# A graph-attention kernel: scatterings without bounds checks but for the last groups, type picks read from TensorE's sums, counting partly with signs, and only the ends of blocks cleared

## The chip, the cores and the metric

One core of one Trainium2 chip runs the whole program. The metric is the device time of one execution in microseconds; a profiled execution gives the trace besides. The core's engines are TensorE (PE; its weight loads are listed apart as PEld), VectorE (DVE), ScalarE (ACT), GpSimd (POOL) and SyncE (SP). Each runs its own instruction list in order and waits for the others on semaphores.

## What is computed

Two graph layers over 6,250 nodes of 128 features and 206,250 edges, which include the self edges. Cut to what matters here:

```python
edge_index = stack([src, dst])
h = maximum(layernorm(x), 0)
x = x + L0(h, edge_attr_128, edge_index, ...)   # softmax over the edges of a source node
h = maximum(layernorm(x), 0)
x = x + L1(h, edge_index, edge_type_4, ...)     # 4 types; softmax over the edges of a (type, target) pair

# L0: scores = ((h Wq)[src] . ((h Wk)[dst] + edges Wek)) Wexp,  values = (h Wv)[dst] + edges Wev
#     out = (values of self edges - segment_sum(softmax(scores) * values, src)) Wout + bout
# L1: x_rel[r] = h W[r];  alpha = leaky(attn[type] . [x_rel[type, src], x_rel[type, dst]])
#     out = segment_sum(softmax(alpha over (type, dst)) * x_rel[type, src], dst)
```

## The kernel before

Nodes are cut into 49 windows of 128 (`WINDOWS`). The edges, as they come, are 403 groups (`IN_GROUPS`) of 512, that is 4 tiles (`TILES`) of 128 edges. Sorted by source window, with each window's run of edges filled up to whole tiles, they are 415 groups (`GROUPS`). The stages follow one another, each a block that all engines enter and leave together:

1. **Setting up and counting** (`one_hots_of`, lines 341 to 353, and the block to line 471). For each group VectorE builds one-hot rows in bf16: of the low digits of both keys (line 348, 1024 columns), of the source window (line 350, 196 columns) and of the 196 keys of target window and type (line 352, 784 columns). TensorE multiplies them (line 450: eight matmuls a group, four of 49 and four of 196 columns), so that `ps_count` adds up how many edges each node and key has. Eight groups of slots are in turn (`COUNT_SLOTS`): VectorE may be eight groups ahead. After every eight groups TensorE turns one window of `h` and projects it to q, k and v (lines 457 and 466); ScalarE rectifies and copies for that (lines 412 to 425). Meanwhile POOL writes zeros over all of `by_src`, 83 DMAs of 1360 KB (line 401).
2. **Sorting** (lines 474 to 598). VectorE works out, first for the sources and then for the targets, where each key's run starts; TensorE helps with sums. It also lists the tiles of `by_dst` to clear (`clear2`, line 560). SP and ScalarE have nothing to do here.
3. **First scattering**. For each of the 403 groups TensorE and ScalarE look up the place of every edge, VectorE masks and picks, and POOL scatters the 512 rows of 544 bytes into `by_src` with four indirect DMAs (line 701), each with a bounds check. A slot of `rows` is free again when its four DMAs have landed.
4. **Fetching**. For each of the 415 groups POOL gathers rows of `kv_table` with four indirect DMAs (line 919, without a bounds check); VectorE picks from `ps_pick`, a PSUM tile, at line 974.
5. **Softmax** and **first weighted sums**, in which ScalarE clears the listed tiles of `by_dst` (line 645, 102 DMAs in a loop that loads each tile's number into a register).
6. **Second scattering** (lines 1626 to 1737). For each of the 415 groups TensorE spreads the key of source and type over the partitions (line 1681, into `ps_pick`), ScalarE copies that to `sources` in SBUF (line 1706), VectorE compares `sources` with the four types (`choose`, four times line 1727), TensorE fetches the features (line 1692), ScalarE keeps them (lines 1709 and 1714), and POOL scatters with four indirect DMAs (line 1666), bounds checked. Padding rows get a place beyond the table (line 1733) and are dropped by the check.
7. **Second softmax** and **second weighted sums**.

## Time and profile before

| | us |
|---|---|
| median of 3 runs | 9234.03 (9226.04 to 9235.82) |
| the profiled execution's own time | 9237.02 |
| its span, first to last instruction | 9234.7 |
| setting up and counting | 0 to 587 |
| sorting | 587 to 619 |
| first scattering, POOL's first to last indirect DMA | 642 to 2741 |
| fetching, likewise | 2758 to 4838 |
| second scattering, likewise | 6042 to 8231 |

Over the span PE is busy for 82%, DVE 66%, POOL 59% and ACT 46%. A shared figure like that says little here, because the stages have different limits; the rows further down are read by stage. A busy PE is not a PE at its peak: its matmuls are pipelined and their ends are modelled. What an engine waited for stands in brackets in a timeline; "issue" means that the profile shows nothing that it waited for.

### The profile page before, as it was taken

What the parts mean: (1) busy time and instruction counts of PE and PEld (TensorE: products, weight loads), DVE (VectorE), ACT (ScalarE), POOL (GpSimd) and SP (SyncE); (2) the same over time, 40 slices, a digit from 0 to 9 for tenths busy, and PEclk for the clock granted to TensorE, in tenths of its full rate; (3) what the DMA queues carried; (4) which work ended last, traced back from release to release, by engine and by line L of the source; (5) the groups of instructions that cost most, each with busy time, mean ns of one, the idle gap of its engine ahead of it and who ended that gap; (6) DMA issues with size and microseconds to landing.
All of it is one profiled execution on the core that took longest, in us unless ns stands there. A gap on an engine that the chain in (4) does not pass through costs nothing. (4 is left out here: it accounts for less than half of the span.)

```text
span 9234.7 us, 235694 instructions
## 1 busy us (share of the span) xinstructions
PE 7541.1 (82%) x63857; PEld 6752.2 (73%) x63858; DVE 6122.6 (66%) x11420; ACT 4250.0 (46%) x13592; POOL 5470.5 (59%) x5734
## 2 busy tenths in 40 slices
PE   6999999999979999999990188988888888830598
PEld 4669999999968888888880177687777777730477
DVE  9989989998965555555547699743333333316899
ACT  0127777777753333333330699622222222210798
POOL 1127777777777777777771222467777777772000
PEclk8889999999989999999995599899999999975799
DMA  6853333333338888888884277322222222254688
GB/s 184 253 147 102 101 103 105 105 104 105 105 105 216 219 220 218 219 219 219 219 198 113 108 230 229 96 52 58 58 58 58 58 58 58 58 47 28 172 225 211
DMA packets 2007469, 1256.88 MB, mean 136 GB/s; under 512 B 915094, under 2 KB 1812971, under 8 KB 2006352
## 3 DMA queue, kind: packets, MB, share of 16 engines
q1 hardware_dynamic: 1323810, 560.82, 24.3%
q0 software_dynamic: 218688, 558.73, 19.7%
q10 hardware_dynamic: 464878, 136.17, 6.5%
q8 instruction: 48, 0.79, 0.0%
q14 instruction: 45, 0.37, 0.0%
HBM read 751.42 MB, written 507.05 MB: 136 GB/s over the span
## 5 line engine op out<-in xcount | busy, mean ns | idle before, releaser
L1666 POOL DMA_INDIRECT by_dst<-sb x1660 | 1683.4, 1014 | 528.1 <-issue 505.5
L701 POOL DMA_INDIRECT by_src<-sb x1612 | 1609.2, 998 | 544.0 <-issue 460.1
L1692 PE MATMUL ps<-sb 128*128 x13280 | 1601.2, 279 | 367.0 <-ACT sb L1714 366.4
L919 POOL DMA_INDIRECT sb<-kv_table,sb x1660 | 1573.9, 948 | 522.4 <-issue 458.6
L1692 PEld LDWEIGHTS ps<-sb 128*128 128x128 f32 x13280 | 1526.1, 190 | 456.2 <-issue 456.2
L1403 PE MATMUL ps<-sb 128*128 128x128 f32 x7488 | 1085.3, 288 | 340.9 <-DVE sb L1377 195.4
L1403 PEld LDWEIGHTS ps<-sb 128*128 128x128 f32 x7488 | 909.9, 192 | 516.1 <-DVE sb L1377 419.3
L796 PE MATMUL ps<-sb 128*128 128x49 f32 (+1 forms) x6448 | 1265.1, 311 | 0.0
L980 DVE TENSOR_TENSOR sb<-sb,ps 128x1024 f32<-128x1024 f32 x415 | 506.7, 1221 | 1005.4 <-DMA sb<-kv_table,sb 995.3
L796 PEld LDWEIGHTS ps<-sb 128*128 128x128 f32 x6448 | 1023.6, 201 | 8.6 <-issue 1.8
L1727 DVE TENSOR_SCALAR sb<-sb 128x512 f32<-128x512 f32 x1660 | 695.3, 482 | 432.7 <-ACT sb L1706 353.9
L1010 PE MATMUL ps<-sb 128*128 128x256 f32 x3320 | 817.6, 389 | 120.0 <-DVE sb L980 113.9
L726 ACT ACTIVATE sb<-ps 128x245 f32<-128x245 f32 x1612 | 599.1, 372 | 517.2 <-PE ps L780 468.9
L1709 ACT ACTIVATE sb<-sb 128x16 f32<-128x16 f32 x415 | 90.3, 218 | 1543.1 <-DMA by_dst<-sb 1543.1
L1010 PEld LDWEIGHTS ps<-sb 128*128 128x128 f32 x3320 | 599.6, 190 | 260.4 <-issue 188.2
L799 PE MATMUL ps<-sb 128*128 128x49 bf16 (+1 forms) x3224 | 699.6, 217 | 0.0
L1733 DVE TENSOR_SCALAR sb<-sb 128x4 f32<-128x4 f32 x415 | 70.5, 170 | 883.2 <-DMA by_dst<-sb 883.2
L780 PE MATMUL ps<-sb 128*128 128x49 bf16 (+1 forms) x3224 | 634.6, 285 | 18.7 <-issue 15.9
L1377 DVE TENSOR_TENSOR sb<-sb 128x512 f32<-128x512 f32 x936 | 642.9, 687 | 0.0
L1334 ACT ACTIVATE sb<-sb 128x128 f32<-128x128 f32 x1872 | 634.7, 386 | 0.0
L947 ACT ACTIVATE sb<-ps 128x512 f32<-128x512 f32 x415 | 247.8, 597 | 803.5 <-PE ps L1025 801.3
L741 ACT ACTIVATE sb<-sb 128x196 f32<-128x196 f32 x1612 | 571.7, 361 | 0.6 <-DVE sb L834 0.6
(236 smaller groups left out, 15399.6 us busy)
## 6 DMA issues: line engine op xcount, KB each, us to landing
sb<-values SPq DMA_DIRECT2D x468, 256.0 KB, 2.8
sb<-by_dst SPq DMA_DIRECT2D x468, 256.0 KB, 3.4
by_src<-sb POOLq DMA_DIRECT2D x83, 1360.0 KB, 17.4
sb<-by_src SPq DMA_DIRECT2D x415, 272.0 KB
values<-sb ACTq DMA_DIRECT2D x415, 256.0 KB
sb<-in_edge_attr SPq DMA_DIRECT2D x381, 256.0 KB
sb<-kv_table,sb POOLq DMA_INDIRECT x1660
by_dst<-sb POOLq DMA_INDIRECT x1660
```

The lines of the kernel that those rows point to most:

```text
L701: pool.indirect_dma_start(by_src[:, :], bass.IndirectOffsetOnAxis(ap=index[:, slot, j:j + 1], axis=0), rows[:, slot, j, :], None, bounds_c ...
L780: last = nc.tensor.matmul(ps_table[:, keys_of[n]], hot[:, slot, :, n * TILES + j], hot_hi[:, slot, keys_of[n], j], start=False, stop=True, ...
L796: nc.tensor.matmul(found_of(slot, n, j), hot_t[:, slot % BANKS, n, j, :], table[:, slot % BANKS, j, keys_of[n]], start=True, stop=False, s ...
L799: last = nc.tensor.matmul(found_of(slot, n, j), same[:, slot % 2, n, j, :], ones_bf[:, 0:width], start=False, stop=True, skip_group_check= ...
L919: pool.indirect_dma_start(kv[:, slot, j, :], None, kv_table[:, :], bass.IndirectOffsetOnAxis(ap=target[:, slot, j:j + 1], axis=0)).then_in ...
L1010: last = nc.tensor.matmul(ps_kv[:, j, :], edge_t[:, slot % BANKS, j * P:(j + 1) * P], w_e[:, :, :].rearrange("p a d -> p (a d)"), start=Tr ...
L1334: last = a.activation(distance[:, slot % BANKS, j, :], count1[:, :], ACT.Abs, bias=minus_key[:, slot % BANKS, j:j + 1])
L1377: v.tensor_tensor(by_head, by_head, columns(slot)[:, :, 0:heads].unsqueeze(3) .to_broadcast([P, TILES, heads, D // heads]), ALU.mult).then ...
L1403: last = nc.tensor.matmul(ps_sum[slot % BANKS][:, 0:D], pick[:, slot % PICKS, j, :], value[:, slot, j, :], start=(j == 0), stop=(j == TILE ...
L1666: pool.indirect_dma_start(by_dst[:, :], bass.IndirectOffsetOnAxis(ap=index[:, slot, j:j + 1], axis=0), rows[:, slot, j, :], None, bounds_c ...
L1692: last = nc.tensor.matmul(ps_feat[slot % 2][:, j, 0:FEAT], pick[:, slot % 2, t, j * P:(j + 1) * P], features[:, bass.ds(w[j], 1), t, :].re ...
L1727: last = v.tensor_scalar(pick[:, slot % 2, t, :], sources[:, slot % BANKS, :], row1[:, t:t + 1], None, ALU.is_equal)
```

## The change

**Scatterings.** In the first scattering the 381 groups that hold no padding (`FULL`) are scattered without a bounds check, 1,524 DMAs, and the last 22 groups with it, 88 DMAs. In the second scattering all 1,660 DMAs lose the check; padding rows now go to rows of their own behind the table (`rest`, an iota made once by POOL), so that they are written and not dropped. **Picks.** `choose` of the second scattering reads `ps_pick` in PSUM; the ScalarE copy to `sources` is gone. **Counting.** In every second group (`SIGNED`, slots 1, 3, 5, 7) VectorE leaves out line 352; ScalarE instead writes sign(key column - own key + 1/2) with four activations, and after all groups VectorE turns those sums into counts by differences of neighbours. The projection is spread over more blocks, and `ps_t` has two buffers instead of three. **Clearing.** The 83 DMAs over `by_src` are gone. In the sorting stage SP clears 53 tiles behind the last block in one DMA and then 24 last tiles of windows, ScalarE 25, each in a loop that loads the tile's number (`clear_ends`).

```diff
-    def one_hots_of(i, hot, hot_hi):
+    def one_hots_of(i, hot, hot_hi, whole=True):
...
+        if not whole:
+            return of_sources
         return nc.vector.tensor_tensor(hot_hi[:, 0:KEYS2, :], high[:, 1, here].unsqueeze(1).to_broadcast([P, KEYS2, TILES]),
                                        count4[:, :, :], ALU.is_equal)
...
+        SIGNED = range(1, EVERY, 2)
...
-                by_clear = by_src.rearrange("(n p r) c -> n p r c", p=P, r=CLEAR * TILES)
-                with pool.Fori(0, GROUPS // CLEAR) as k:
-                    pool.dma_start(by_clear[bass.ds(k, 1), :, :, :].rearrange("a p r c -> (a p) r c"),
-                                   zeros[:, :].unsqueeze(1).to_broadcast([P, CLEAR * TILES, PAY])).then_inc(emptied, 16)
...
-                pipelined(act, WINDOWS, [rectify, copy_turned, take])
+                def signs(g, slot, turn):
+                    wait(act, counted, g - COUNT_SLOTS + 1)
+                    for j in range(TILES):
+                        last = nc.scalar.activation(hot_hi[:, slot, 0:KEYS2, j], count4[:, :, 0], ACT.Sign,
+                                                    bias=half_less[:, bass.ds(g * TILES + j, 1)])
+                    last.then_inc(signs_ready, 1)
...
+                pipelined(act, WINDOWS, [(0, signs_of_some), (0, rectify), (2, copy_turned), (6, take)])
...
+                v.tensor_scalar(half_less[:, :], high[:, 1, :], 0.5, -1.0, ALU.subtract, ALU.mult).then_inc(less_ready, 1)
...
-                pipelined(pe, WINDOWS, [count_some, turn_h, project])
+                pipelined(pe, WINDOWS, [(0, count_some), (1, turn_h), (4, project)])
...
+        def clear_ends(engine, ends, emptied):
+            with engine.Fori(ends.start, ends.stop) as i:
+                g = engine.value_load(clear1[0:1, bass.ds(i, 1)], min_val=0, max_val=TILES_MAX - 1)
+                engine.dma_start(by_src_t[bass.ds(g, 1), :, :].rearrange("a p c -> (a p) c"), zeros[:, :]).then_inc(emptied, 16)
...
+            @block.sync
+            def _(sp):
+                sp.wait_ge(listed, 1)
+                g = sp.value_load(clear1[0:1, WINDOWS:WINDOWS + 1], min_val=0, max_val=TILES_MAX)
+                sp.dma_start(by_src_t[bass.ds(g, SPARE_TILES), :, :].rearrange("a p c -> p a c"),
+                             zeros[:, :].unsqueeze(1).to_broadcast([P, SPARE_TILES, PAY])).then_inc(emptied_first, 16)
+                clear_ends(sp, range(0, WINDOWS // 2), emptied_first)
...
+                def scatter_whole(i, slot, turn):
+                    begin(i, slot, turn)
+                    for j in range(TILES):
+                        pool.indirect_dma_start(
+                            by_src[:, :], bass.IndirectOffsetOnAxis(ap=index[:, slot, j:j + 1], axis=0),
+                            rows[:, slot, j, :], None).then_inc(scattered[slot], 16)
...
+                pipelined(pool, FULL, [scatter_whole])
+                pipelined(pool, IN_GROUPS, [scatter_cut], start=FULL)
...
                         pool.indirect_dma_start(
                             by_dst[:, :], bass.IndirectOffsetOnAxis(ap=index[:, slot, j:j + 1], axis=0),
-                            rows[:, slot, j, :], None, bounds_check=NPOS - 1,
-                            oob_is_err=False).then_inc(scattered[slot], 16)
+                            rows[:, slot, j, :], None).then_inc(scattered[slot], 16)
...
-                    wait(pe, sources_copied, i - 1)
+                    wait(pe, pick_ready, i - 1)
...
-                    act.wait_ge(sources_spread, i + 1)
-                    wait(act, pick_ready, i - BANKS + 1)
-                    nc.scalar.activation(sources[:, slot % BANKS, :], ps_pick[slot % 2][:, :],
-                                         ACT.Copy).then_inc(sources_copied, 1)
...
-                        last = v.tensor_scalar(pick[:, slot % 2, t, :], sources[:, slot % BANKS, :], row1[:, t:t + 1],
+                        last = v.tensor_scalar(pick[:, slot % 2, t, :], ps_pick[slot % 2][:, :], row1[:, t:t + 1],
```

VectorE's list in the counting loop, one group before (`sb` is a tile in SBUF, `ps` one in PSUM, ISA a register step):

```order
L348 ISA
L348 TENSOR_TENSOR sb<-sb 128x1024
L350 ISA
L350 TENSOR_TENSOR sb<-sb 128x196
L352 ISA
L352 TENSOR_TENSOR sb<-sb 128x784
```

and now, a signed group and the whole group behind it (every line number is one or four higher):

```order
L349 ISA
L349 TENSOR_TENSOR sb<-sb 128x1024
L351 ISA
L351 TENSOR_TENSOR sb<-sb 128x196
L75 REGISTER_ALU
L349 ISA
L349 TENSOR_TENSOR sb<-sb 128x1024
L351 ISA
L351 TENSOR_TENSOR sb<-sb 128x196
L356 ISA
L356 TENSOR_TENSOR sb<-sb 128x784
```

The operation of 784 columns is gone from every second group. ScalarE's list at the same place, one block of eight groups before:

```order
L412 ISA
L412 ACTIVATE sb<-sb 128x128
L75 REGISTER_ALU
L418 ACTIVATE sb<-ps 128x128
L421 REGISTER_ALU
L75 ISA
L423 ISA
L423 ACTIVATE sb<-ps 128x128
L425 ACTIVATE sb<-ps 128x256
```

and now the end of a block, the last two of its sixteen sign activations and what follows them:

```order
L440 ISA
L440 ACTIVATE sb<-sb 128x196
L440 ISA
L440 ACTIVATE sb<-sb 128x196
L75 REGISTER_ALU
L422 ISA
L422 ACTIVATE sb<-sb 128x128
L426 REGISTER_ALU
L75 REGISTER_ALU
L428 ACTIVATE sb<-ps 128x128
```

The sign activations stand in the list ahead of the rectifying and copying of the same turn. SP's list between the counting and the first scattering, before:

```order
L61 COMPARE_AND_BRANCH
L391 DMA kv_table<-sb 128x256
L382 UNCONDITIONAL_BRANCH
L688 UNCONDITIONAL_BRANCH
L623 DMA sb<-in_edge_attr 128x4x128 x6
```

and now:

```order
L554 TENSOR_LOAD sb
L554 ISA x2
L555 ISA
L555 DMA by_src<-sb 128x53x136
L544 UNCONDITIONAL_BRANCH
L544 ISA
L545 TENSOR_LOAD sb
L545 ISA x2
L546 ISA
L546 DMA by_src<-sb 128x136
L544 REGISTER_ALU
L544 COMPARE_AND_BRANCH
```

SP's sorting stage, which was empty, now holds one large DMA and a loop of 24 small ones; the rows from line 544 on are the loop's body. ScalarE's has such a loop of 25.

## Rows read from the trace of the kernel before

**Rows 1.** Busy time by stretch; columns: us, engines' busy (instructions), clock, DMA, GB/s

```profile
91.00:571.00 480.00, 466.09 (x3211) 333.43 (x3211) 480.00 (x1153) 48.30 (x186) 100.09 (x80) 0.82 0.87 250
642.00:2741.00 2099.00, 2050.54 (x22392) 1889.98 (x22390) 1860.44 (x2793) 1571.12 (x5614) 1607.83 (x1612) 0.99 0.33 103
2759.00:4838.00 2079.00, 1961.19 (x14857) 1799.22 (x14856) 1060.60 (x1239) 740.34 (x2476) 1573.11 (x1660) 1.00 0.82 217
6042.00:8231.00 2189.00, 1767.58 (x14883) 1678.57 (x14881) 843.59 (x2475) 496.84 (x1236) 1683.18 (x1660) 0.99 0.20 57
```

**Rows 2.** Groups of the page; busy us, mean ns | idle before, releasers

```profile
L1666 POOL DMA_INDIRECT by_dst<-sb x1660 | 1683.4, 1014 | 528.1 <-issue 505.5
L701 POOL DMA_INDIRECT by_src<-sb x1612 | 1609.2, 998 | 544.0 <-issue 460.1
...
L919 POOL DMA_INDIRECT sb<-kv_table,sb x1660 | 1573.9, 948 | 522.4 <-issue 458.6
```

**Rows 3.** Timeline, counting stage; start, us, engine, line, tiles, count [idle]

```profile
300.90 0.67 DVE L348 TENSOR_TENSOR sb<-sb 128x1024 bf16<-128x1024 bf16 x1
...
301.67 0.55 DVE L352 TENSOR_TENSOR sb<-sb 128x784 bf16<-128x784 bf16 x1
301.84 0.21 PEld L457 LDWEIGHTS ps<-sb 128*128 128x128 f32 x1
...
302.15 0.67 DVE L348 TENSOR_TENSOR sb<-sb 128x1024 bf16<-128x1024 bf16 x1
...
303.49 3.55 PEld L450 LDWEIGHTS ps<-sb 128*128 128x128 bf16 x31 [0.48 <-issue]
```

**Rows 4.** Timeline, seven blocks later, TensorE's weight loads

```profile
371.86 0.16 PEld L457 LDWEIGHTS ps<-sb 128*128 128x128 f32 x1
...
372.82 1.66 PEld L450 LDWEIGHTS ps<-sb 128*128 128x128 bf16 x15 [0.18 <-issue]
```

**Rows 5.** Busy time of both stretches; the clock stands after POOL's busy time

```profile
301.00:306.00 5.00, 4.97 (x34) 3.88 (x35) 5.00 (x13) 1.03 (x4) 0.54 (x1) 0.68 1.00 282
371.00:376.00 5.00, 4.92 (x35) 3.63 (x35) 5.00 (x13) 1.03 (x4) 1.23 (x1) 1.00 1.00 284
```

**Rows 6.** Timeline, first weighted sums, ScalarE activations with a bias by partition

```profile
5402.92 0.68 ACT L1334 ACTIVATE sb<-sb 128x128 f32<-128x128 f32 x2
```

**Rows 7.** Timeline, sorting stage, VectorE

```profile
590.62 0.21 DVE L557 TENSOR_TENSOR sb<-sb,ps 128x49 f32<-128x49 f32 x1
...
618.27 0.59 DVE L585 TENSOR_SCALAR sb<-ps 128x415 f32<-128x415 f32 x1
```

**Rows 8.** Line 645's DMAs from 4964 on: ns min/median/max, first and last

```profile
L645 ACTq DMA_DIRECT2D by_dst<-sb x73: 338/339/339, 4963.9 to 5068.3; - x73
```

**Rows 9.** Line 645's DMAs of the whole run, the first behind a 3.3 MB one

```profile
L645 ACTq DMA_DIRECT2D by_dst<-sb x102: 337/339/57342, 4864.9 to 5068.3; - x102
```

**Rows 10.** DMA issues of the page: count, KB each, us to landing

```profile
by_src<-sb POOLq DMA_DIRECT2D x83, 1360.0 KB, 17.4
```

**Rows 11.** POOL's groups of line 701 from 642 to 1000 us

```profile
L701 POOL DMA_INDIRECT by_src<-sb x269 | 277.1, 1030 | 134.5 <-issue 80.2 <-ACT sb L716 52.8 <-DVE sb L843 1.5
```

**Rows 12.** The same from 1000 to 2700 us

```profile
L701 POOL DMA_INDIRECT by_src<-sb x1312 | 1302.1, 992 | 400.0 <-issue 371.4 <-ACT sb L741 27.7 <-DVE sb L843 0.6
```

**Rows 13.** Timeline, first scattering stage, VectorE's line 834

```profile
654.80 1.18 DVE L834 TENSOR_TENSOR sb<-ps,sb 128x980 f32<-128x980 f32 x1 [0.36 <-PE ps L799]
...
659.84 1.18 DVE L834 TENSOR_TENSOR sb<-ps,sb 128x980 f32<-128x980 f32 x1 [0.36 <-PE ps L799]
```

**Rows 14.** Timeline, first scattering stage, POOL

```profile
1502.73 0.97 POOL L701 DMA_INDIRECT by_src<-sb  x1 [0.30 <-issue]
```

**Rows 15.** Timeline, second scattering stage, VectorE and POOL

```profile
7001.84 1.67 DVE L1727 TENSOR_SCALAR sb<-sb 128x512 f32<-128x512 f32 x4 [0.96 <-ACT sb L1706]
7002.04 1.20 POOL L1666 DMA_INDIRECT by_dst<-sb  x1 [0.30 <-issue]
```

**Rows 16.** Groups of VectorE in the fetching stage, 3000 to 4000 us

```profile
L974 DVE TENSOR_SCALAR sb<-ps,sb 128x512 f32<-128x512 bf16 x199 | 148.1, 744 | 0.0
```

More of the change, by code:

```diff
@@ L362, in gnn_kernel @@
         COUNT_SLOTS = EVERY
+        assert EVERY % 2 == 0
+        SIGNED = range(1, EVERY, 2)
+        LAST_SIGNED = max(g for g in range(IN_GROUPS) if g % EVERY in SIGNED)
+        LAST_WHOLE = max(g for g in range(IN_GROUPS) if g % EVERY not in SIGNED)
+        half_less = sb(st, [P, COLS])
+        steps = sb(st, [P, KEYS2])
+        rises = sb(st, [P, KEYS2])
         hot = sb(st, [P, COUNT_SLOTS, P, 2 * TILES], BF16)
@@ L368, in gnn_kernel @@
         kv = sb(st, [P, SLOTS, KV])
-        ps_t = [ps(st, [P, 512]) for _ in range(BANKS)]
+        ps_t = [ps(st, [P, 512]) for _ in range(2)]
         ps_qkv = [ps(st, [P, 512]) for _ in range(BANKS)]
-        ps_count = [ps(st, [P, n]) for n in (WINDOWS, KEYS2)]
+        ps_count = [ps(st, [P, n]) for n in (WINDOWS, KEYS2, KEYS2)]
+        less_ready = sem("less_ready")
+        signs_ready = sem("signs_ready")
+        step = sem("step")
         hot_ready = sem("hot_ready")
@@ L445, in count @@
                     pe.wait_ge(hot_ready, i + 1)
+                    if slot in SIGNED:
+                        pe.wait_ge(signs_ready, turn * len(SIGNED) + SIGNED.index(slot) + 1)
                     for n in range(2):
+                        into = 2 if n == 1 and slot in SIGNED else n
+                        begin, end = (SIGNED[0], LAST_SIGNED) if into == 2 else (0, LAST_WHOLE if into == 1 else IN_GROUPS - 1)
                         for j in range(TILES):
-                            first = isinstance(i, int) and i == 0 and j == 0
-                            final = isinstance(i, int) and i == IN_GROUPS - 1 and j == TILES - 1
-                            last = nc.tensor.matmul(ps_count[n][:, :], hot[:, slot, :, n * TILES + j],
+                            first = isinstance(i, int) and i == begin and j == 0
+                            final = isinstance(i, int) and i == end and j == TILES - 1
+                            last = nc.tensor.matmul(ps_count[into][:, :], hot[:, slot, :, n * TILES + j],
                                                     hot_hi[:, slot, keys_of[n], j], start=first, stop=final)
```

80 lines of the change are left out of this document (54 added, 26 removed).

## The prediction

> **What bounds the kernel now.** I read the stages apart first [rows 1], then POOL's groups [rows 2], then timelines inside the three stages that the edits touch. In the counting stage VectorE is busy for 480.00 of 480 us [rows 1]: it is the bound, and TensorE waits for it. A group costs it 1.25 us (300.90 to 302.15), of which line 352 is 0.48 (301.67 to 302.15) [rows 3]; a block of eight groups costs 10.0, as the projection's load comes back after (371.86 - 301.84) / 7 = 10.0 [rows 3, 4]. In the three stages of indirect DMAs the bound is POOL. Its instructions leave 0.30 us between them, put down to nothing but issue [rows 2, 14], and 1,612 of them in 2,099 us are 1.30 each, 1,660 in 2,079 are 1.25, 1,660 in 2,189 are 1.32 [rows 1]: duration plus that pause, end to end. TensorE's 98% in the first scattering looks like a bound too, but early in the stage, when slots are still free, VectorE's line 834, which waits for TensorE, comes every 5.04 us (654.80 to 659.84) [rows 13]; a group of four DMAs takes POOL 2,099 / 403 = 5.21. So TensorE's limit lies 0.17 us below POOL's and will be met soon.
>
> **Counting.** Every second group loses line 352, so VectorE's block is 4 x 1.25 + 4 x 0.77 = 8.1 us, against 10.0. What is late next is TensorE. Its loads come 31 in 3.55 us when nothing holds them back [rows 3]; with the last one's matmul some 3.7 us for four groups (an estimate), 7.5 for eight. Turning and projecting a window adds 1.65 us where the granted clock of the stretch is 0.68 and 0.96 where it is 1.00 [rows 3 to 5], so the block is 9.15 or 8.5 us. The clock falls now while TensorE idles for VectorE in every group; with it the bound, no idle time is left, as in the first scattering, where the clock is 0.99 at 98% busy [rows 1]. I take 8.5. ScalarE gets sixteen sign activations of 196 columns a block. Two of 128 columns with such a bias take 0.68 us [rows 6], so one costs between 0.34 and, if all of it grew with the columns, 0.52; with the 1.03 us that it does now per block [rows 5] that is 6.5 to 9.4 us. I take 0.40 and 7.4: hidden behind TensorE, but at the upper end ScalarE would be the bound. So 49 blocks gain 49 x 1.5 = 74 us; the ends are 49 x 1.9 = 93 (TensorE no bound) and 49 x 0.6 = 29 (ScalarE the bound). From it go some 5 us, an estimate from the same rows: one more VectorE operation of 1,612 columns ahead, four projections in place of two behind the last block, three short VectorE operations at the end. **Counting: -69, between -88 and -24.** The clearing that goes from POOL there was off the path: VectorE never waited, and its 83 DMAs lay beside it. It costs nothing to lose, unless its replacement does.
>
> **Sorting.** The replacement stands on SP and ScalarE in a stage of 32 us, where nothing covers it for long. The list is ready just behind line 557 of the first sort, at 590.8, and VectorE's last operation ends at 618.9 [rows 7]; everybody leaves together. The loop of line 645 is the same code, and takes (5068.3 - 4963.9) / 72 = 1.45 us a turn [rows 8]. ScalarE's 25 turns end near 590.8 + 1 + 36 + its landing = 630: 11 us late. SP's 24 turns are 35 us, but they stand behind a DMA of 53 tiles, 3.7 MB in 6,784 pieces of 544 bytes. In the softmax stage the loop's first DMA, behind 10,240 small pieces, took 57.3 us to issue [rows 9], which is 38 for 6,784; at the 250 GB/s with which pieces of this size were written in the counting stage [rows 1, 10] it is 15. I take 15, since the pieces are those: SP ends near 592 + 15 + 35 + landing = 644. **Sorting: +25, between +11 (no wait) and +48.** The first scattering's edge loads stand behind this on SP, so all of it is on the path.
>
> **First scattering.** 1,524 of 1,612 DMAs lose the check. The trace has no scattering without it. The nearest row is the fetching's line 919, an indirect DMA without a check: 948 ns, against 0.97 us for an undisturbed checked one [rows 2, 14]; I put these 26 ns down to the check and not to the direction. Over the undisturbed 0.97 lies an excess, 1030 ns on the mean until 1000 us, 992 after [rows 11, 12], which I keep. So -1,524 x 26 ns = -40 us, and POOL's group becomes 5.11 us, still above the 5.04 of the chain behind TensorE [rows 13]. Ends: nothing, if the 26 ns are the direction's, and 5.04 x 403 against 2,099, -68. **-40, between 0 and -68.**
>
> **Second scattering.** Here two things go. The mean is 1014 ns [rows 2]; a DMA that begins while VectorE runs line 1727 takes 1.20 us instead of 0.97 [rows 14, 15]. Line 1727 is a comparison from SBUF to SBUF of 512 columns at 0.42 us, and the fetching stage, where VectorE's picks come out of PSUM at 744 ns [rows 16], shows a mean of 948, so no excess at all. The change makes line 1727 such a pick. I expect 948: -1,660 x 66 ns = -110 us. Of it 26 ns are the check and 40 the excess; if only the excess goes it is -66, if only the check, -43, if neither, 0. The new cost, four picks of 0.74 instead of 0.42, lies beside POOL: VectorE's 843.59 us are 2.0 a group, and become 3.3 of 5.0; TensorE's 1767.58 are 4.3 a group [rows 1], under POOL's 5.0. ScalarE's copy was hidden and gains nothing. The padding rows that are now written, 3% more pieces, find the DMA engines at a share of 0.20 [rows 1]. **-110, between 0 and -110.**
>
> That a DMA of POOL's is held up by some VectorE operations and not by others is what the row of 1.20 us shows. The Trainium skill's page "SBUF — State Buffer", section "SBUF: two separate sides", says that the two engines share a port pair which one of them holds for a whole instruction, for VectorE's faster modes on SBUF; by that no excess is left in the second scattering, 9040, and the rival below in which it stays, 9107, has no place. Against the change speaks the page "VectorE: DVE Perf Modes", section "Rules for kernel authors": with many operations on a matmul's output, copy it to SBUF first. Four picks are many, and VectorE does get slower by 1.3 us a group by the rows; if VectorE were the stage's bound, the rule would make it 415 x 1.3 = 540 us longer, but [rows 1] show that it is busy for 39% of it.
>
> **Sum.** -69 + 25 - 40 - 110 = -194 against the profiled execution's 9237.0: 9043. That execution lay 3 us above the median of the runs, so 9040 on the median.
>
> **Rivals.** (a) The check is free and the 26 ns belong to the direction: the first scattering gains nothing, the second 66: -69 + 25 - 66 = -110, 9124. For it speaks that no row has both forms of one direction. (b) The excess of the second scattering stays, since VectorE is busy for longer now: -43 there, 9107. Against it speaks the fetching stage. (c) More than forecast: without the check the first scattering also loses its excess and meets the chain at 5.04, and SP's large DMA is no obstacle: -69 + 11 - 68 - 110 = -236, 8998. (d) Slower: the unchecked scattering is the longer instruction. At the 1030 ns that POOL shows until 1000 us [rows 11] as the mean of both stages it costs 1,524 x 32 + 1,660 x 16 ns = +76 us, so -69 + 25 + 76 = +32, 9266; it decides from a mean of some 1020 ns on. Nothing shows such a form; the fetching's 948 speaks against it. (e) No difference: the scatterings keep their pace with and without the check, and the counting, bound by ScalarE, gains what the clearing costs: -24 + 25, 9238.
>
> **Chances.** Forecast 0.62, (a) 0.12, (b) 0.08, (c) 0.09, (d) 0.05, (e) 0.04. A measurement of this kernel can tell some 0.2%, 18 us, from no change; faster by more: 0.91, within: 0.04, slower: 0.05. The range from 8970 to 9135 takes in the forecast with its bounds and (a) to (c), and leaves out (d) and (e): 0.09, and what I haven't thought of.
>
> **What the profile after would show.** Counting: a block of 8.5 us, VectorE waiting for TensorE, the clock near 1.00; a block of 9.1 at a low clock, or 9.4 with ScalarE always busy, would show my bound wrong. Sorting: a stage of some 57 us with SP's loop last. First scattering: a median near 948 ns and a group of 5.1 us. Second scattering: 948 ns with hardly any above, no DMA of 1.2 us, the picks at 0.7 us each. Medians of 974 in the scatterings would make it (a), an unchanged tail in the second (b). The forecast is wrong altogether if POOL begins to wait there for TensorE or VectorE, or if its instructions get longer.

## The result, and the profile after

The changed kernel takes 9076.85 us (median of 4 runs, 9073.56 to 9078.35) beside 9232.49 for the kernel before on the same chip (4 runs). The ratio is 0.9831, with a 95% interval of 0.9819 to 0.9842: 156 us less. The forecast was 9040, 192 us less, with a range of 8970 to 9135. The profiled executions are 9073.56 us after and 9237.02 before, with spans of 9071.8 and 9234.7; everything below is about these 163 us between the spans.

A cut of both spans at POOL's indirect DMAs shows where they went. "Counting" ends where the counts are first copied out of PSUM, "sorting" at the first scattering's first DMA, and the scatterings and the fetching run from the first DMA's start to the last one's. The last column is what the prediction had (us).

| part of the span | before | after | difference | forecast |
|---|---|---|---|---|
| counting and what is ahead of it | 586.0 | 503.5 | -82.5 | -69 |
| sorting, to the first scattered row | 55.4 | 78.2 | +22.8 | +25 |
| first scattering | 2099.4 | 2084.2 | -15.2 | -40 |
| between | 17.5 | 17.8 | +0.3 | 0 |
| fetching | 2078.8 | 2076.0 | -2.8 | 0 |
| softmax, first sums, up to the heads' DMAs | 1059.7 | 1066.5 | +6.8 | 0 |
| heads' DMAs, to the second scattering | 145.0 | 146.2 | +1.2 | 0 |
| second scattering | 2188.2 | 2095.4 | -92.8 | -110 |
| rest | 1004.5 | 1003.9 | -0.6 | 0 |

First the busy time by stretch, the same four stages as in [rows 1]: us, then each engine's busy time with its instructions, the granted clock, the DMA engines' share and GB/s.

```profile
91.00:505.00 414.00, 410.75 (x3310) 348.81 (x3308) 401.84 (x991) 405.63 (x981) 0.00 (x0) 1.00 0.05 16
582.00:2666.00 2084.00, 2049.43 (x22397) 1891.33 (x22395) 1867.47 (x2793) 1564.54 (x5615) 1579.45 (x1612) 1.00 0.33 104
2684.00:4760.00 2076.00, 1961.86 (x14859) 1799.21 (x14857) 1060.72 (x1239) 740.65 (x2476) 1570.33 (x1660) 1.00 0.82 218
5973.00:8068.00 2095.00, 1764.74 (x14878) 1677.87 (x14876) 1258.48 (x2476) 298.70 (x825) 1589.52 (x1660) 0.99 0.22 62
```

In counting, VectorE's 480 of 480 has become 402 of 414, TensorE stands at 411, ScalarE at 406 (from 48 of 480; its records overlap, so this is an upper bound, see the experiments), POOL at 0 (from 100), and the clock went from 0.82 to 1.00. In the second scattering POOL's busy time fell by 94 us, and the stage by as much.

Next the page's groups of POOL and of the new picks, to be held against [rows 2]: line, engine, operation, tiles, count, busy us, mean ns, idle before.

```profile
L1740 POOL DMA_INDIRECT by_dst<-sb x1660 | 1590.9, 958 | 519.4 <-issue 504.6
L990 POOL DMA_INDIRECT sb<-kv_table,sb x1660 | 1571.2, 947 | 522.5 <-issue 458.7
...
L764 POOL DMA_INDIRECT by_src<-sb x1524 | 1492.4, 979 | 552.4 <-issue 477.7
...
L1797 DVE TENSOR_SCALAR sb<-ps,sb 128x512 f32<-128x512 f32 x1660 | 1131.1, 743 | 107.7 <-PE ps L1765 51.7
```

An unchecked scatter of the second scattering costs 958 ns, not the fetching's 947. Its spread is gone; the view of that line alone gives minimum, median and maximum, here of the kernel after:

```profile
L1740 POOL DMA_INDIRECT by_dst<-sb x1660: 954/959/984, 5972.4 to 8067.9; - x185
```

And of the kernel before:

```profile
L1666 POOL DMA_INDIRECT by_dst<-sb x1660: 967/974/1317, 6042.0 to 8230.2; - x185
```

The medians are 15 ns apart, and the maximum falls from 1317 to 984: the first is the check, the second the excess over the undisturbed DMA. The experiments below part them.

The first scattering gained little, and the reason was already in the trace of before. VectorE's line that waits for TensorE (834 before, 905 after), with its count, ns, first and last start, in the kernel before:

```profile
L834 DVE TENSOR_TENSOR sb<-ps,sb x403: 1177/1179/1189, 634.7 to 2709.9; 128x980 f32<-128x980 f32 x135
```

In the kernel after:

```profile
L905 DVE TENSOR_TENSOR sb<-ps,sb x403: 1177/1179/1187, 575.3 to 2649.9; 128x980 f32<-128x980 f32 x135
```

From first to last it is 2075.2 us before and 2074.6 after, 5.16 us a group in both, and TensorE is busy for 99% of the time in both. Busy time from 1300 to 2500 us (columns as above), before:

```profile
1300.00:2500.00 1200.00, 1190.20 (x13007) 1096.74 (x13005) 1081.00 (x1625) 912.50 (x3250) 917.03 (x929) 1.00 0.34 105
```

After:

```profile
1300.00:2500.00 1200.00, 1188.82 (x12999) 1097.06 (x12998) 1085.50 (x1626) 906.86 (x3251) 908.52 (x928) 1.00 0.33 105
```

So TensorE set the pace all along; an experiment below tests it in the kernel after. What changed is how far POOL ends behind it: its last DMA started 31 us after VectorE's last line 834 (2740.9), and now 16 us after (2665.9). These 15 us are the whole gain. Rows from a stretch of eight groups in the timeline of after show why 5.16 is not the 5.04 that the prediction used; start, us, line, and in brackets the idle time ahead with what ended it:

```profile
1003.71 1.18 DVE L905 TENSOR_TENSOR sb<-ps,sb 128x980 f32<-128x980 f32 x1 [0.34 <-PE ps L870]
1009.41 1.18 DVE L905 TENSOR_TENSOR sb<-ps,sb 128x980 f32<-128x980 f32 x1 [0.94 <-PE ps L870]
1014.54 1.18 DVE L905 TENSOR_TENSOR sb<-ps,sb 128x980 f32<-128x980 f32 x1 [0.29 <-PE ps L870]
...
1034.69 1.18 DVE L905 TENSOR_TENSOR sb<-ps,sb 128x980 f32<-128x980 f32 x1 [0.34 <-PE ps L870]
1040.40 1.18 DVE L905 TENSOR_TENSOR sb<-ps,sb 128x980 f32<-128x980 f32 x1 [0.94 <-PE ps L870]
```

Most intervals are 5.04, but the loops are written out for six groups, and at each turn one interval is 5.70 (1003.71 to 1009.41, 1034.69 to 1040.40); the mean of six is (1040.40 - 1009.41) / 6 = 5.165.

In the sorting stage the new clearing is seen on SP's queue (timeline of after; the first row is the large DMA, the second the loop of 24 tiles):

```profile
510.53 0.41 SPq L555 DMA_DIRECT2D by_src<-sb  x1
512.01 46.80 SPq L546 DMA_DIRECT2D by_src<-sb  x24
```

Of the loop's DMAs alone (ns min/median/max, first and last start), one is 10.9 us long, the first, which stands behind the large DMA:

```profile
L546 SPq DMA_DIRECT2D by_src<-sb x24: 337/340/10919, 512.0 to 558.5; - x24
```

VectorE's timeline at the end of its sort:

```profile
536.84 0.59 DVE L645 TENSOR_SCALAR sb<-ps 128x415 f32<-128x415 f32 x1
560.49 0.26 DVE L656 TENSOR_SCALAR sb<-sb 128x196 f32<-128x196 f32 x1 [23.06 <-PEq L549]
```

VectorE's sort is done at 537.4, and the block ends only at 560.5, when SP's loop has. The last of ScalarE's 25 tiles was issued at 549.5.

### The profile page after: what moved, and what is told of

The parts are those of the page before. It is cut to its first block and busy times, and to the rows that moved or that the text cites. A ratio compares the mean times of both kernels' runs of the same rounds, so it can differ in the third digit from the quotient of the medians.

```text
span 9071.8 us, 233274 instructions
## 1 busy us (share of the span) xinstructions
PE 7457.6 (82%) x63857; PEld 6751.7 (74%) x63858; DVE 6454.5 (71%) x11225; ACT 4405.5 (49%) x13981; POOL 5251.4 (58%) x5652
## 5 line engine op out<-in xcount | busy, mean ns | idle before, releaser
L1740 POOL DMA_INDIRECT by_dst<-sb x1660 | 1590.9, 958 | 519.4 <-issue 504.6
L764 POOL DMA_INDIRECT by_src<-sb x1524 | 1492.4, 979 | 552.4 <-issue 477.7
L1051 DVE TENSOR_TENSOR sb<-sb,ps 128x1024 f32<-128x1024 f32 x415 | 506.7, 1221 | 1004.5 <-DMA sb<-kv_table,sb 1000.2
L1797 DVE TENSOR_SCALAR sb<-ps,sb 128x512 f32<-128x512 f32 x1660 | 1131.1, 743 | 107.7 <-PE ps L1765 51.7
L905 DVE TENSOR_TENSOR sb<-ps,sb 128x980 f32<-128x980 f32 x403 | 475.0, 1179 | 169.2 <-PE ps L870 169.2
```

The lines of the kernel that those rows point to most:

```text
L764: pool.indirect_dma_start(by_src[:, :], bass.IndirectOffsetOnAxis(ap=index[:, slot, j:j + 1], axis=0), rows[:, slot, j, :], None).then_inc ...
L1740: pool.indirect_dma_start(by_dst[:, :], bass.IndirectOffsetOnAxis(ap=index[:, slot, j:j + 1], axis=0), rows[:, slot, j, :], None).then_inc ...
L1797: last = v.tensor_scalar(pick[:, slot % 2, t, :], ps_pick[slot % 2][:, :], row1[:, t:t + 1], None, ALU.is_equal)
```

## The experiments

The kernels of one group of runs stood on one chip beside the kernel before, so each time is given as its difference to that; the changed kernel's own is -155.6. The parts of the span are cut as in the table above. Before the experiments, three things were open: whether the check or the direction makes a scatter dearer than the fetching's gather; what in the second scattering lengthened the DMAs; and which engine binds the two stages whose terms missed most, counting and the first scattering.

**The checks back.** Both scatterings check every DMA again, with the picks left in PSUM, and the fetching, which never had a check, gets one. Padding rows of the second scattering are dropped again.

```diff
-  rows[:, slot, j, :], None).then_inc(scattered[slot], 16)
+  rows[:, slot, j, :], None, bounds_check=NPOS - 1,
+  oob_is_err=False).then_inc(scattered[slot], 16)
...
-  IndirectOffsetOnAxis(ap=target[:, slot, j:j + 1], axis=0)).then_inc(fetched[slot], 16)
+  IndirectOffsetOnAxis(ap=target[:, slot, j:j + 1], axis=0),
+  bounds_check=WINDOWS * P - 1, oob_is_err=False).then_inc(fetched[slot], 16)
```

> The changed kernel with the bounds checks back in both scatterings, and one added to the fetching, which had none before or after. Theory: a check costs some 16 ns of an indirect DMA wherever it stands (the first scattering's own two kinds in the changed kernel have floors of 958 unchecked and 972 checked). Then the second scattering goes from 958 to 974 ns, +27 us over 1660 DMAs with the picks still from TensorE's sums; the first scattering's mean from 979 to 995, which puts POOL's group at 4 x (0.995 + 0.305) = 5.20 us against the 5.165 of the chain ahead of it, so +0 to +15 us; the fetching's 946.5 becomes 962, +26 us. In all +53 to +68 us, 9130 to 9145 us. Rival 1: the difference between 947 and 974 ns is wholly that of direction, the check is free: all three stages as now, 9077 us. Rival 2: a check costs only where rows are written: fetching stays at 947, +27 to +42 us in all.

It took 9197.83 us, -31.0: 125 us of the gain are gone, more than any theory gave. Its groups on the page:

```profile
L991 POOL DMA_INDIRECT sb<-kv_table,sb x1660 | 1656.3, 998 | 522.6 <-issue 469.8
L1742 POOL DMA_INDIRECT by_dst<-sb x1660 | 1613.5, 972 | 519.3 <-issue 502.9
...
L764 POOL DMA_INDIRECT by_src<-sb x1524 | 1524.9, 1001 | 538.4 <-issue 448.7
```

A scatter pays 14 ns for the check (958 to 972), a gather 51 (947 to 998). So both of the prediction's readings fail: the 26 ns between [rows 2]'s gather and [rows 14]'s scatter were neither all check nor all direction, but 11 of direction and 15 of check. By stage: second scattering +22.4 us, fetching +85.1, first scattering +16.4, which puts that stage at 2100.6, where it was before. In the first scattering the checked DMA's 972 ns would still fit into TensorE's group, 4 x (0.972 + 0.305) = 5.11; it is the excess over it, 1019 ns on the mean until 1000 us, that lets POOL fall behind at first. VectorE's line runs from 575.1 to 2651.7 here, 5.166 a group as ever. The second scattering, checked but with its picks from PSUM, is flat: 971, 972 and 988 ns are its minimum, median and maximum.

**The copy back.** ScalarE copies TensorE's sums to SBUF in the second scattering, as before, and VectorE picks from that copy; no check.

```diff
+  act.wait_ge(sources_spread, i + 1)
+  wait(act, pick_ready, i - BANKS + 1)
+  nc.scalar.activation(sources[:, slot % BANKS, :], ps_pick[slot % 2][:, :],
+                       ACT.Copy).then_inc(sources_copied, 1)
...
-  v.tensor_scalar(pick[:, slot % 2, t, :], ps_pick[slot % 2][:, :], row1[:, t:t + 1],
+  v.tensor_scalar(pick[:, slot % 2, t, :], sources[:, slot % BANKS, :], row1[:, t:t + 1],
```

> The changed kernel with ScalarE's copy of TensorE's sums back in the second scattering, VectorE picking from that copy again; no bounds check. Theory: of the 56 ns that the second scattering's DMA lost (1014 to 958), 16 were the check's and 40 came with VectorE's picks out of its own memory or ScalarE's copy. Then the mean goes from 958 to 998 ns, its spread comes back, and the stage is 1660 x 40 ns = 66 us longer: 9143 us. Rival: the check alone took all of it, and the mean stays at 958 to 962: 9077 to 9083 us.

It took 9155.73 us, -73.1, and the stage 2180.1 us, +84.7. **ScalarE's copy alone** is the same, but the picks still read PSUM (the lines are the edit against the run above):

```diff
-  v.tensor_scalar(pick[:, slot % 2, t, :], sources[:, slot % BANKS, :], row1[:, t:t + 1],
+  v.tensor_scalar(pick[:, slot % 2, t, :], ps_pick[slot % 2][:, :], row1[:, t:t + 1],
```

> The changed kernel with ScalarE's copy of TensorE's sums back in the second scattering, but VectorE still picks from the sums in PSUM, after the copy is done (the copy is read by nobody); no bounds check. With copy and picks from the copy both back, the DMA's mean was 1009 ns against 958. Theory V: it is VectorE's picks out of its own memory that lengthen POOL's DMAs: the mean stays at 958 to 962 ns, the stage at 2095 to 2100 us, in all 9077 to 9082 us. Theory S: it is ScalarE's copy: mean near 1009 ns, the stage near 2180 us, 9155 us. Theory M, both have a part: between, some 985 ns and 9115 us.

On its chip it came out at -155.9, 9087.27 us beside 9243.18 for the kernel before, with a stage of 2094.5 us. The groups of copy and picks back:

```profile
L1742 POOL DMA_INDIRECT by_dst<-sb x1660 | 1675.3, 1009 | 516.5 <-issue 505.8
...
L1803 DVE TENSOR_SCALAR sb<-sb 128x512 f32<-128x512 f32 x1660 | 694.6, 481 | 438.2 <-ACT sb L1781 360.7
```

Those of the copy alone:

```profile
L1742 POOL DMA_INDIRECT by_dst<-sb x1660 | 1589.6, 958 | 519.6 <-issue 505.2
...
L1804 DVE TENSOR_SCALAR sb<-ps,sb 128x512 f32<-128x512 f32 x1660 | 1131.3, 744 | 397.9 <-ACT sb L1782 347.0
```

ScalarE's copy costs POOL nothing. What lengthened its DMAs was VectorE's pick out of SBUF. At 481 ns it is the faster pick, and it costs 51 ns on the mean of every DMA; beside the slower one, 744 ns out of PSUM, no excess is seen. The spread with copy and picks back (ns min/median/max) hides a simple picture: three DMAs in four lie within 10 ns of the 958, and one in four, nearly always the third of its group, is over 100 ns longer. The kernel before has the same shares.

```profile
L1742 POOL DMA_INDIRECT by_dst<-sb x1660: 954/958/1282, 5966.7 to 8146.8; - x185
```

The two terms of the second scattering don't simply add. Beside picks from PSUM the check costs 14 ns (958 to 972); beside picks from SBUF it costs 5 on the mean (1009 here, 1014 with the check in the kernel before). So the excess is 42 ns where DMAs are checked and 51 where they aren't; why is open.

That VectorE's picks on SBUF hold POOL up agrees in kind with the Trainium skill's page "SBUF — State Buffer", section "SBUF: two separate sides", by which VectorE in a fast mode on SBUF and GpSimd exclude each other for a whole instruction; no row shows whether these picks ran in such a mode. The rule of the Trainium skill's page "VectorE: DVE Perf Modes", section "Rules for kernel authors", to copy a matmul's output to SBUF first where many operations read it, is what this kernel followed before: here it makes the picks 263 ns shorter and the stage 85 us longer.

**Longer loops in the first scattering.** The loops of ScalarE, TensorE and VectorE are written out for 12 groups a turn instead of 6.

```diff
-  pipelined(dve, IN_GROUPS, [(0, one_hots), (4, pick), (4, place), (2, compare)])
+  pipelined(dve, IN_GROUPS, [(0, one_hots), (4, pick), (4, place), (2, compare)], turns=2)
```

> The changed kernel with the first scattering's loops on ScalarE, TensorE and VectorE written out for 12 groups a turn in place of 6; POOL's and SyncE's loops are as they were. Theory: the first scattering is bound by the chain ahead of POOL, and its mean of 5.165 us a group is five groups at 5.05 and one, in which the loop turns, at 5.7. With half the turns the chain comes to (11 x 5.05 + 5.7) / 12 = 5.10, under POOL's own 4 x (0.979 + 0.305) = 5.14, so 5.14 binds: 403 groups x 0.03 = 10 us less, up to 20 if POOL's turn was in that too; 9057 to 9067 us. Rival: POOL binds already, and the time stays within 3 us of 9077.

It took 9324.61 us, +95.8 against the kernel before, and the first scattering 2344.7 us. In its timeline the interval at the turn is 14.6 us, and the others are near 5.1:

```profile
942.18 1.18 DVE L906 TENSOR_TENSOR sb<-ps,sb 128x980 f32<-128x980 f32 x1 [0.36 <-PE ps L871]
956.76 1.18 DVE L906 TENSOR_TENSOR sb<-ps,sb 128x980 f32<-128x980 f32 x1 [9.70 <-PE ps L871]
961.79 1.18 DVE L906 TENSOR_TENSOR sb<-ps,sb 128x980 f32<-128x980 f32 x1 [0.19 <-PE ps L871]
```

TensorE's own waits there, line, what it waited for, total us, times and longest, from 900 to 1100 us, in which the loop turns three times:

```profile
PE ps L852 <- issue: 10.9, 3, 3.8
PE ps L871 <- issue: 7.1, 3, 2.4
```

So at each turn TensorE waits twice for nothing but its own instructions, 3.6 and 2.4 us on the mean. The record of the branch that closes its loop is 3.3 to 4.0 us long, against 0.215 in the loop of six; VectorE's and ScalarE's branches stay at 0.056 and 0.045. Half as many turns, each far dearer.

The waits are 6.0 of some 9.5 us that the turn adds. Beside them TensorE runs at a lower clock for a while. Busy time around the turn shown (columns as above):

```profile
943.00:946.00 3.00, 0.66 (x10) 0.46 (x7) 2.88 (x5) 0.81 (x2) 2.18 (x3) 1.00 0.18 53
946.00:956.00 10.00, 6.18 (x30) 5.40 (x31) 1.06 (x3) 2.40 (x10) 2.12 (x2) 0.52 0.27 77
956.00:1014.00 58.00, 58.00 (x637) 53.69 (x637) 52.22 (x78) 43.90 (x159) 43.16 (x44) 1.00 0.32 98
```

TensorE is busy for 0.66 of the 3 us before, then the granted clock is 0.52 over 10 us, the lower of its two levels (1.2 GHz) for nearly all of them, and it is back at 1.00 behind them. The trace shows such a stretch behind each of the stage's 31 turns. That fetching a loop twice as long is the cause of the waits fits these rows, but it was not tested by itself. The theory behind the run, that TensorE's chain and its turn set the pace, is not refuted by it, but this was no way to shorten it.

**More work on TensorE in the first scattering.** Four of the eight turns of the one-hots are done twice.

```diff
+  for j in range(TILES):
+      nc.tensor.transpose(ps_hot_t[:, 0, j, :], hot[:, slot, :, j], ident_bf[:, :])
```

> The changed kernel with four of TensorE's eight turns of one-hots in each of the 403 groups of the first scattering done twice (12 turns for 8), into the same columns; nothing else. Turns lie 0.055 us apart there, so TensorE has 0.22 us more in each group. Theory: TensorE's own row sets the first scattering's pace of 5.165 us a group (busy 495 of 500 us), POOL follows: all of it comes through, 403 x 0.22 = +89 us in the stage, 2173 us, 9163 us in all. Rival: POOL sets it at 4 x (0.979 + 0.305) = 5.14 and TensorE has room: the stage is less than 40 us longer.

The stage took 2155.3 us, +71.1, and the whole 9148.73 in one run. TensorE is busy throughout (1000 to 1500 us, columns as above):

```profile
1000.00:1500.00 500.00, 499.28 (x5606) 462.75 (x5604) 440.50 (x655) 364.19 (x1306) 380.46 (x375) 1.00 0.32 101
```

Of 0.22 us added to a group 0.18 come through. The other 0.04 are TensorE's idle time at the loop's turn: 9.5 us in 1000 before line 851 in the changed kernel, 1.4 in all here. POOL looks idle for a quarter of the time, but isn't: its DMAs have grown from 980 to 1016 ns on the mean (1000 to 2000 us),

```profile
L764 POOL DMA_INDIRECT by_src<-sb x748 | 760.1, 1016 | 240.4 <-issue 240.4
```

and with its pause of 0.305 us between two DMAs a group of four takes 5.28 of the 5.345 us. What parts the two engines is the lag. POOL's first DMA of a group starts some 7 us behind VectorE's line of that group from the first to the last hundred, where 26 us would be a full set of slots (see below). So slots are free, and POOL holds nobody back: TensorE binds this stage. Why POOL's DMAs grow when there is more time for them is open. (One more sign that TensorE sets the pace: in the run with two more turns in counting, below, VectorE's line took 2067.4 us from its first to its last start in this stage, 7.2 less than in the changed kernel for a reason that is open, and the stage was 7.1 us shorter.)

**More work in counting**, on one engine at a time: two more signs on ScalarE, one more comparison on VectorE, or two more turns on TensorE in each block, into places that nobody reads.

```diff
+  for n in range(2 if slot == SIGNED[-1] else 0):
+      nc.scalar.activation(spare_signs[:, n, :], count4[:, :, 0], ACT.Sign, bias=half_less[:, 0:1])
...
+  if slot == COUNT_SLOTS - 1:
+      nc.vector.tensor_tensor(spare_hot[:, :, :], high[:, 1, 0:TILES].unsqueeze(1).to_broadcast([P, KEYS2, TILES]),
+                              count4[:, :, :], ALU.is_equal)
...
+  for n in range(2):
+      nc.tensor.transpose(ps_t[slot % 2][:, 128 * (n + 1):128 * (n + 2)], h[:, slot, :], ident[:, :])
```

> The changed kernel with two more sign activations on ScalarE in each of the 49 counting blocks (18 for 16), into a tile that nobody reads; nothing else. A block is 8.27 us now, in which TensorE, VectorE and ScalarE all show no idle time to speak of (VectorE is idle 1.4 us of 180, the others none). A sign takes its turn of ScalarE in some 0.40 to 0.52 us. Theory A, ScalarE's 16 signs bind: each block is 0.8 to 1.04 us longer, the counting +39 to +51 us. Theory P, TensorE binds and ScalarE has room of its own (signs at 0.40 and four other activations make 7.9 us): +0.3 to +0.5 us a block, +15 to +25 us. Theory D, VectorE binds: as P.

> The changed kernel with one more comparison of 784 columns on VectorE in each of the 49 counting blocks (5 for 4), into a tile that nobody reads; nothing else. Two groups lie 0.77 and 1.25 us apart in VectorE's row, so this operation is worth 0.48 us there. Theory D, VectorE binds at 4 x (0.77 + 1.25) = 8.1 us of 8.27: +0.48 us a block, +24 us. Theory P or A, another engine binds and VectorE has 0.17 us of room: +0.31 us a block or less, +0 to +15 us.

> The changed kernel with two more turns of a 128x128 tile on TensorE in each of the 49 counting blocks (3 for 1), into columns that nobody reads; nothing else. In the trace the turn and the projection together take 0.96 us of TensorE's block, and the turn some 0.3 of it. Theory P, TensorE binds: +0.4 to +0.6 us a block, +20 to +30 us. Theory A or D, another engine binds: TensorE takes it up in part, 0 to +10 us.

Counting ended 30.1, 15.0 and 10.7 us later, which over 49 blocks is 0.61, 0.31 and 0.22 us a block (9094.8, 9084.67 and 9078.83 us in all, one run each). What was added is 0.70 us (two spare signs in ScalarE's timeline), 0.48, and 0.31 (two turns in TensorE's). Busy time from 300 to 480 us, in the changed kernel itself:

```profile
300.00:480.00 180.00, 180.00 (x1459) 154.26 (x1458) 178.59 (x440) 180.00 (x440) 0.00 (x0) 1.00 0.05 16
```

With two more signs:

```profile
300.00:480.00 180.00, 175.50 (x1358) 142.68 (x1356) 165.83 (x407) 180.00 (x446) 0.00 (x0) 0.94 0.04 15
```

With one more comparison:

```profile
300.00:480.00 180.00, 178.64 (x1409) 147.28 (x1408) 180.00 (x443) 179.76 (x422) 0.00 (x0) 1.00 0.05 15
```

With two more turns:

```profile
300.00:480.00 180.00, 180.00 (x1465) 155.02 (x1463) 173.43 (x426) 179.60 (x425) 0.00 (x0) 1.00 0.05 15
```

The engine that gets more shows no idle time, and VectorE and TensorE show some where another gets more (beside the signs VectorE 14 us and TensorE 4.5; beside the turns VectorE 7). ScalarE's busy time can't tell, since its records overlap: in the changed kernel a sign's is 1711 ns long on the mean, while the next one starts 0.46 us behind it.

```profile
L440 ACT ACTIVATE sb<-sb 128x196 bf16<-128x196 bf16 x352 | 182.7, 1711 | 0.0
```

No single theory holds for the changed kernel. Each engine lets most of its own addition through, ScalarE 88%, TensorE 70%, VectorE 64%. (With two more signs the granted clock is 0.94, so some of ScalarE's share may be a slower TensorE.) Taken back from the lengthened blocks, an engine alone would need 8.26 + 0.61 - 0.70 = 8.17 us (ScalarE), 8.26 + 0.22 - 0.31 = 8.17 (TensorE) and 8.26 + 0.31 - 0.48 = 8.09 (VectorE): three engines level within 0.1 us, in a block of 8.26. The change has balanced them; to take work from one of them would bring little.

**The old clearing back.** POOL clears the whole array during counting again, and no end tiles are cleared.

```diff
+  with pool.Fori(0, GROUPS // 5) as k:
+      pool.dma_start(by_clear[bass.ds(k, 1), :, :, :].rearrange("a p r c -> (a p) r c"),
+                     zeros[:, :].unsqueeze(1).to_broadcast([P, 5 * TILES, PAY])).then_inc(emptied, 16)
```

> The changed kernel with the old clearing back: POOL's 83 DMAs clear the whole of the first scattered array during the counting, and the end tiles are not cleared again by SyncE and ScalarE. It tells whether the counting could have become shorter with the clearing as it was. Theory 1: the 83 DMAs take as long as in the kernel before (first to last about 480 us of its counting), so they end at some 570 to 590 us, later than the counting's 505 us, and hold the next stage back: the counting's gain of 82 us is nearly lost, and the sorting's 22 us come back; in all +40 to +65 us against the changed kernel, 9115 to 9140 us. Theory 2: the clearing DMAs were only spread thin over the longer counting and are done before 505 us: the kernel is 15 to 22 us faster than the changed one, and end tiles alone would have been the dearer choice.

It took 9115.59 us in one run, -115.5. Counting ended at 504.2, as in the changed kernel, so the DMAs that went with the clearing are no part of the counting's gain. But POOL was still clearing (its timeline; the first row is five of the 83 DMAs, the second the first step of the sort):

```profile
545.48 6.34 POOL L415 DMA_DIRECT2D by_src<-sb  x5 [26.70 <-issue]
...
576.92 0.20 POOL L557 MEMSET sb<- 128x128 f32 x1 [22.87 <-POOLq L396]
```

Sorting took 127.1 us in place of 78.2, and the first row is scattered at 631.4 us, 10 us ahead of the kernel before and 50 behind the changed one. The clearing, done at 577, had just been hidden behind the old counting, which ended at 586.0. Theory 1 holds at its lower end. So the change of counting and the change of clearing belong together: without the second, 72 of the first's 82 us are lost. The prediction called the clearing "off the path", which was true of the kernel before and not of the shorter stage.

**Three queues for the end tiles.** SP clears 18, ScalarE 18, and POOL issues the large DMA and 13.

```diff
-  clear_ends(sp, range(0, WINDOWS // 2), emptied_first)
+  clear_ends(sp, range(0, 18), emptied_first)
...
+  pool.dma_start(by_src_t[bass.ds(g, SPARE_TILES), :, :].rearrange("a p c -> p a c"),
+                 zeros[:, :].unsqueeze(1).to_broadcast([P, SPARE_TILES, PAY])).then_inc(emptied_third, 16)
+  clear_ends(pool, range(36, WINDOWS), emptied_third)
```

> The changed kernel with the end tiles cleared by three queues: SyncE 18 tiles, ScalarE 18, and POOL the large one past the last block and 13 tiles. Theory: the sorting stage (55.6 us) ends on SyncE's queue, 10.9 us for the large DMA's issue and 24 turns of 1.53. With 18 turns at 1.53 to 1.59 on the longest queue and some 2 us to land, the clearing is done 31 us after the list is (541 us in the trace), just behind VectorE's sort at 537.4: the stage loses 16 to 19 us, 9058 to 9061 us. Rival: the descriptors of three queues share the DMA engines with the large one, whose landing of 16 us and more holds the others back: the stage loses less than 8 us.

It took 9055.06 us, -173.7, ratio 0.981 (0.9794 to 0.9826), with sorting at 62.1 us, -16.1, as the theory had it. POOL's issue of the large DMA took 2.51 us, where it had held SP's queue for 10.9, and VectorE's wait fell from 23.06 to 7.00:

```profile
511.43 2.51 POOL L573 DMA_DIRECT2D by_src<-sb  x1 [4.08 <-issue]
...
544.79 0.26 DVE L660 TENSOR_SCALAR sb<-sb 128x196 f32<-128x196 f32 x1 [7.00 <-PEq L550]
```

**The best of these.** Three queues as above, and the clearing of by_dst in the first softmax shared by ScalarE's and SP's queues.

```diff
-  clear_tiles(act, by_dst_t, clear2, cleared_dst)
+  clear_tiles(act, by_dst_t, clear2, cleared_dst, 0, HALF_CLEAR)
...
+  clear_tiles(sp, by_dst_t, clear2, cleared_too, HALF_CLEAR, WINDOWS + SPARE_TILES)
```

> The changed kernel with the end tiles cleared by three queues, as in the run before (its sorting stage went from 78.2 to 62.1 us, count's end to the first indirect DMA), and the clearing of the second scattered array in the first softmax shared: ScalarE's queue 51 tiles, SyncE's 51 or 52 behind its own loads. Theory: VectorE waits 7.1 us there for ScalarE's first exponential, which stands behind 102 loop turns of the clearing; with half of them the exponential is ready before VectorE asks: -7 to -9 us beside the -16 us of the sorting stage, 9046 to 9054 us. Rival: SyncE's share ends later than ScalarE's did, or the loads of the softmax wait behind it, and the second part gives nothing or costs: 9055 to 9062 us.

It took 9062.81 us on a chip on which the kernel before took 9243.18 (9 runs): -180.4, ratio 0.9804 (0.9791 to 0.9818, 5 runs). That beats both kernels. Whether the second part adds anything can't be told from the times, since the interval overlaps that of the three queues alone. In the traces VectorE's wait for ScalarE's first exponential is gone, while a wait for the loads of scores grew from 14.1 to 17.0 us. VectorE's waits from 4760 to 5060 us (line, for what, total, times, longest) in the changed kernel:

```profile
DVE sb L1253 <- DMA sb<-scores: 14.1, 1, 14.1
...
DVE sb L1314 <- ACT sb L1216: 7.1, 1, 7.1
```

In this one:

```profile
DVE sb L1259 <- DMA sb<-scores: 17.0, 1, 17.0
```

## Why the prediction was right, and where it was off

**Counting, -69 forecast, -82.5 measured.** The mechanism held: half of line 352 gone, VectorE no longer alone at the bound, the clock at 1.00 with TensorE's idle time gone. The block was to be 8.5 us, from TensorE; it is 8.26. The mis-sized term is the 7.5 us for eight groups, from an estimate for the last matmul behind each 31 loads: beside the 0.96 of turn and projection, which came out as foreseen, 7.30 are left for them. That is 49 x 0.2 = 10 of the 13.5 us; the rest lies at the ends and was not taken apart. The fear for ScalarE was justified: a sign, taken at 0.40 us, takes its turn every 0.46, and with 16 of them ScalarE stands level with TensorE. Spreading the projection over more blocks and the two buffers of `ps_t` were not tested by themselves.

**Sorting, +25 and +22.8.** Right by its steps: SP's loop ended last, its turns at 1.53 us against 1.45 forecast, and the large DMA held its queue for 10.9 us against 15.

**First scattering, -40 and -15.2.** The step that failed is the first: "the bound is POOL" there, from 1,612 DMAs that fill 2,099 us. POOL's durations do fill it, but they stretch with the pace that TensorE sets. Two things hid the real bound. One interval of 5.04 us [rows 13] was taken for TensorE's pace, where the first and last start of the same line give 5.16. And the 5.21 that was divided out of the stage holds a lag that was paid once: at 4 x (1.030 + 0.305) = 5.34 us a group [rows 11] POOL fell from 7 to 26 us behind VectorE's line in the first 120 groups, until all slots were full. From then on it ran at TensorE's pace, with an excess of only 992 - 972 = 20 ns [rows 12]. POOL's pause stayed at 0.305 us all the same; it is VectorE that waits for its DMAs once the slots are full. VectorE's wait in the kernel before, 1300 to 2500 us (for what, total, times, longest), of which there is none from 642 to 1000:

```profile
DVE sb L843 <- DMA by_src<-sb: 53.7, 184, 0.4
```

That these waits shift VectorE's operations so that they meet POOL's DMAs less often fits the rows, but was not tested. So the most to be had was the lag, some 20 us, of which 15 came; the 26 ns times 1,524 never had a place to come from.

**Second scattering, -110 and -92.8.** Both causes were right, and the experiments part them: 14 ns of check and 42 of excess, against 26 and 40 (or, the check taken first, 5 and 51). What was mis-sized is the check, because the undisturbed unchecked scatter was equated with the gather; a scatter is 11 ns dearer, 1660 x 11 = 18 us, about the 17 by which the term missed. The prediction named that choice, between check and direction, as open.

**Not forecast: +6.8 in the softmax.** ScalarE's clearing loop, the same code, takes 1.53 us a turn (the median from issue to issue) after and 1.45 before, over 102 turns, and the first exponential waits behind it. In the experiments that leave this loop as it is, it was 1.46 in three builds (parts of 1060 to 1063 us) and 1.53 in the others (1066 to 1073). So the loop's own code doesn't set it; what in a build does is open.

**The rivals.** (a), check free, is refuted by the checked gather and scatter; (b) and (d) by the flat 958 ns; (e) by the totals; (c)'s loss of the excess in the first scattering did come in part, but TensorE took its worth. The sum under (e) leaves out the 3 us between the profiled execution and the median; with them it is 9235.

In sum: -82.5 + 22.8 - 15.2 - 92.8 is -167.7 where -194 was forecast; +6.8 and the small parts make it -162.8. The total lies in the range because the two largest terms had the right cause. The first scattering's had the wrong one, and it was luck that the term was small enough for its 25 us not to show.

## What to carry to other kernels

Before an engine is called the bound of a loop, read the pace of the neighbour that feeds it from its first and last start over the whole loop: an interval in the middle misses the loop's turns, and a stage divided by its count contains the lag that was paid once. A queue that follows a slower engine can fall behind only until the slots between them are full; here, taking 19 ns from each of its instructions gave back 15 us of that lag and no more. And where VectorE works beside POOL's indirect DMAs, a slower operation out of PSUM can be the cheaper one. And work that is off the path in a long stage can be on it once the stage is shorter, as the old clearing was.

## What the runs showed of the hardware

- A bounds check costs 14 ns on an indirect scatter (958 to 972) and 51 on a gather (947 to 998); unchecked, the scatter is the dearer by 11, checked, the gather by 26. Beside VectorE's picks from SBUF the scatter's check costs 5 on the mean (1009 to 1014).
- VectorE's comparison from SBUF to SBUF made POOL's scatters 51 ns longer on the mean (1009 against 958, up to 1282); beside the same from PSUM the longest was 984.
- At the turn of a TensorE loop written out for 12 groups two groups lay 14.6 us apart, at the turn of one for 6 they lay 5.7, and elsewhere near 5.1. Two waits of TensorE, 3.6 and 2.4 us on the mean, made 6.0 us of it, and the granted clock was 0.52 over 10 us (946 to 956), after TensorE had been busy for 0.66 of 3. Neither VectorE's nor ScalarE's branches grew.
- The issue of one large DMA with many pieces held SP's next DMA for 10.9 us; POOL's instruction for the same DMA was done in 2.5.
